# Expert tiles of the first layer: rows fetched through a table of tokens in place of rows scattered into sorted order

### What does this kernel compute?

```python
# first layer, feed-forward
logits = t @ switch_w + switch_b                # 4096 x 8
route_prob = softmax(logits); routes = argmax(route_prob)
for e in range(8):
    h = gelu(t @ w1[e] + b1[e])                 # 128 -> 512
    y = h @ w2[e] + b2[e]                       # 512 -> 128
    out = where(routes == e, y, out)
out = out * max(route_prob)
x = layernorm(x + out)
```

### What does the change do?

In the first layer the rows are stored in token order in a DRAM tensor whose row 0 is zero. VectorE splits each position into a tile and a row, and builds two kinds of one-hot matrices: the row within its tile, and the tile times the token's number plus one. TensorE adds up the products of 32 pairs of them, which gives a table, 128 rows by 40 tiles, of the token in every place (0 where there is none). From it come the indices with which GpSimd fetches rows (up to eight tiles ahead into a ring of eight) and those with which it stores outputs (unused places go to dump rows). The store of one tile and the fetch of the tile eight on take turns. In the second layer the scatter stays; its loads use the ring of eight. The diff is cut to its core.

```diff
+XS_RING = 8
+LISTED = RTILES[0] + 1
+ONE_HOTS = 4
...
+        listing = [max_store[0][:, 0:P]] + [max_store[0][:, P + n * LISTED:P + (n + 1) * LISTED] for n in range(5)]
+        row_no, list_no, dump_no = listing[0:3]
+        fetch_at, put_at = (m.bitcast(I32) for m in listing[3:5])
+        token_no = listing[5][:, 0:TILES]
...
+        pos_tile = part(TILES).bitcast(I32)
+        pos_tilef, pos_row = part(TILES), part(TILES)
+        in_list, token_in = (part(TILES * LISTED).rearrange("p (t n) -> p t n", t=TILES) for _ in range(2))
+        in_row = v_all[:, :].rearrange("p (t n) -> p t n", t=TILES)
+        unused, dump_at = part(LISTED), part(LISTED)
...
-        xs, xsT = ([part(n) for p in range(2)] for n in (ROW, D))
+        xs = [part(ROW) for p in range(XS_RING)]
+        xsT = [part(D) for p in range(2)]
...
-                             x[:, g * BT:(g + 1) * BT, :]).then_inc(res_in[g], 16)
+                             x[:, g * BT:(g + 1) * BT, :]).then_inc(res_in, 16)
...
-            def expert_rows(l):
-                sp.wait_ge(scattered[l].sem, scattered[l].done(SLOTS[l] - 1))
...
-                def load(j, p):
-                    sp.wait_ge(xs_out[l].sem, xs_out[l].reuse(j))
-                    sp.dma_start(xs[p], xs_d[l][bass.ds(j * P, P), :]).then_inc(xs_in[l][p].sem, 16)
...
-                load(0, 0)
-                load(1, 1)
-                with sp.Fori(0, RTILES[l] // 2) as m:
-                    for p in range(2):
-                        load(2 * m + 2 + p, p)
+            sp.wait_ge(const_step, CONSTS)
+            sp.dma_start(x1_d[0:1, :], zeros[0:1, :]).then_inc(x1_stored, 16)
+            for g in range(BLOCKS):
+                sp.wait_ge(normed[0].sem, normed[0].done(g))
+                sp.wait_ge(first_normed[0].sem, first_normed[0].done(g))
+                sp.dma_start(x1_d[1 + g * BLOCK:1 + (g + 1) * BLOCK, :].rearrange("(t p) d -> p t d", p=P),
+                             xa_rows[:, g * BT:(g + 1) * BT, 0:D]).then_inc(x1_stored, 16)
...
+            def sorted_rows():
+                sp.wait_ge(scattered.sem, scattered.done(SLOTS[1] - 1))
...
+                def load(j, r):
+                    sp.dma_start(xs[r], xs_d[bass.ds(j * P, P), :]).then_inc(xs_in[1][r].sem, 16)
...
+                assert (RTILES[1] + 1) % XS_RING == 0
+                for r in range(XS_RING):
+                    load(r, r)
+                with sp.Fori(1, (RTILES[1] + 1) // XS_RING) as m:
+                    for r in range(XS_RING):
+                        sp.wait_ge(xs_out[1].sem, xs_out[1].done(XS_RING * (m - 1) + r))
+                        load(XS_RING * m + r, r)
...
-
-            def scatter(l):
-
-                for s in range(SLOTS[l]):
+            for to, pattern, base, step in ((row_no, [[1, P]], 0, 0), (list_no, [[1, LISTED]], 0, 0),
+                                            (token_no, [[P, TILES]], 1, 1), (dump_no, [[P, LISTED]], DUMP + 1, 1)):
+                nc.gpsimd.iota(to, pattern, base=base, channel_multiplier=step, allow_small_or_imprecise_dtypes=True)\
+                    .then_inc(numbered, 1)
+
+
+            def scatter():
+
+                for s in range(SLOTS[1]):
                     if s:
-                        pool.wait_ge(scattered[l].sem, scattered[l].done(s - 1))
+                        pool.wait_ge(scattered.sem, scattered.done(s - 1))
                         set_homes(s)
...
                     for t in range(TILES):
-                        nc.gpsimd.indirect_dma_start(xs_d[l], bass.IndirectOffsetOnAxis(pos[s][:, t:t + 1].bitcast(U32), 0),
-                                                     xa_rows[:, t, :], None).then_inc(scattered[l].sem, 16)
-
-            def store_experts(l):
+                        nc.gpsimd.indirect_dma_start(xs_d, bass.IndirectOffsetOnAxis(pos[s][:, t:t + 1].bitcast(U32), 0),
+                                                     xa_rows[:, t, :], None).then_inc(scattered.sem, 16)
+
+            def fetch_experts():
+
+                def fetch(j):
+                    if j >= XS_RING:
+                        pool.wait_ge(xs_turned[0].sem, xs_turned[0].done(j - XS_RING))
+                    pool.sem_inc(waited[1], 1)
+                    nc.gpsimd.indirect_dma_start(xs[j % XS_RING][:, 0:D], None, x1_d,
+                                                 bass.IndirectOffsetOnAxis(fetch_at[:, j:j + 1].bitcast(U32), 0))\
+                        .then_inc(xs_in[0][j % XS_RING].sem, 16)
+
+                def put(j):
+                    pool.wait_ge(y_ready[0].sem, y_ready[0].done(j))
+                    pool.sem_inc(waited[1], 1)
+                    nc.gpsimd.indirect_dma_start(ys_d, bass.IndirectOffsetOnAxis(put_at[:, j:j + 1].bitcast(U32), 0),
+                                                 ys[j % TILE_SET], None).then_inc(y_stored[0][j % TILE_SET].sem, 16)
+
+                for j in range(XS_RING):
+                    fetch(j)
+                pool.wait_ge(fetch_step, 4)
+                for j in range(RTILES[0]):
+                    put(j)
+                    if j + XS_RING < LISTED:
+                        fetch(j + XS_RING)
+
+            def store_experts():
+                l = 1
...
+            def list_tokens():
+
+                for t in range(TILES):
+                    if t == 0:
+                        pe.wait_ge(list_step, 2)
+                    if t % (TILES // ONE_HOTS) == 0:
+                        pe.wait_ge(row_step, 1 + t // (TILES // ONE_HOTS))
+                    last = mm(banks[2][:, 0:LISTED], in_row[:, t, :], token_in[:, t, :], start=t == 0, stop=t == TILES - 1)
+                last.then_inc(listed, 1)
+
...
-                def turn(j, p, fill):
-                    pe.wait_ge(xs_in[l][p].sem, xs_in[l][p].done(fill))
+                def turn(j, n, fill):
+                    r, p = n % XS_RING, n % 2
+                    pe.wait_ge(xs_in[l][r].sem, xs_in[l][r].done(fill))
                     pe.wait_ge(xs_out[l].sem, xs_out[l].reuse(j))
-                    nc.tensor.transpose(banks[p][:, 0:P], xs[p][:, 0:D], ident[:, :]).then_inc(xs_turned[l].sem, 1)
+                    nc.tensor.transpose(banks[p][:, 0:P], xs[r][:, 0:D], ident[:, :]).then_inc(xs_turned[l].sem, 1)
...
                 turn(1, 1, 0)
-                def tiles(m, count):
+                def tiles(m, rounds, odd, count):
+
...
                     for k in range(count):
-                        j, p = TILE_SET * m + 1 + k, (1 + k) % 2
+                        j, p, n = TILE_SET * m + 1 + k, (1 + k) % 2, TILE_SET * odd + k + 2
                         up(j, p)
-                        turn(j + 1, 1 - p, TILE_SET // 2 * m + k // 2 + 1)
+                        turn(j + 1, n, rounds + n // XS_RING)
                         down(j - 1, 1 - p, es[k])
                 sets, left = divmod(RTILES[l] - 1, TILE_SET)
-                with pe.Fori(0, sets) as m:
-                    tiles(m, TILE_SET)
-                tiles(sets, left)
+                with pe.Fori(0, sets // 2) as m:
+                    tiles(2 * m, m, 0, TILE_SET)
+                    tiles(2 * m + 1, m, 1, TILE_SET)
+                tiles(sets - 1, sets // 2, 0, TILE_SET)
+                tiles(sets, sets // 2, 1, left)
                 down(RTILES[l] - 1, 0, expert(RTILES[l] - 1)[0])
...
             rank(0)
+            list_tokens()
             experts(0)
...
                 assert steps[0] == PLACE_STEP[l], steps
+                if l == 0:
+                    step(ts(pos_tile, pos[0][:, :], 7, None, ALU.arith_shift_right))
+                    step(nc.vector.tensor_copy(pos_tilef, pos_tile))
+                    dve.wait_ge(numbered, 4)
+                    tt(in_list, list_no.unsqueeze(1).to_broadcast([P, TILES, LISTED]),
+                       pos_tilef.unsqueeze(2).to_broadcast([P, TILES, LISTED]), ALU.is_equal).then_inc(list_step, 1)
+                    step(stt(pos_row, pos_tilef, float(-P), r_posf, ALU.mult, ALU.add))
+                    dve.wait_ge(list_step, 1)
+                    tt(token_in, in_list, token_no.unsqueeze(2).to_broadcast([P, TILES, LISTED]), ALU.mult)\
+                        .then_inc(list_step, 1)
+                    for n in range(ONE_HOTS):
+                        own = slice(n * TILES // ONE_HOTS, (n + 1) * TILES // ONE_HOTS)
+                        tt(in_row[:, own, :], row_no.unsqueeze(1).to_broadcast([P, TILES // ONE_HOTS, P]),
+                           pos_row[:, own].unsqueeze(2).to_broadcast([P, TILES // ONE_HOTS, P]), ALU.is_equal)\
+                            .then_inc(row_step, 1)
...
+
+                if l == 0:
+                    dve.wait_ge(listed, 1)
+                    nc.vector.tensor_copy(fetch_at, banks[2][:, 0:LISTED]).then_inc(fetch_step, 1)
+                    ts(unused, banks[2][:, 0:LISTED], 0.5, None, ALU.is_lt).then_inc(fetch_step, 1)
+                    dve.wait_ge(fetch_step, 2)
+                    tt(dump_at, unused, dump_no, ALU.mult).then_inc(fetch_step, 1)
```

(37 more changed lines are left out.)

### Where does the old version spend its time?

How to read it: one execution, slowest core, us unless ns; L and a number is a source line. 1 busy time by engine, 2 the same in 40 slices (tenths; PEclk the granted TensorE clock), 3 DMA queues, 4 the chain that set the end, 5 groups by cost and what they waited for, 6 DMA issues and landing times.

```text
span 1470.1 us, 30098 instructions
## 1 busy us (share of the span) xinstructions
PE 1227.8 (84%) x9504; PEld 619.3 (42%) x9505; DVE 1046.1 (71%) x1867; ACT 864.9 (59%) x1427; POOL 378.1 (26%) x425
## 2 busy tenths in 40 slices
PE   6289999999999999999983199379997999899990
PEld 4022222222222222222252199245556433689970
DVE  7589999999999999999644055659997411345538
ACT  5158888888888888888872055432224433455543
POOL 5100000000000000000313544156660077344443
PEclk9579999999999999999995599679999899999995
DMA  5300000000000000004172122500000011122233
GB/s 164 116 23 23 22 12 16 23 23 23 24 23 23 14 12 23 23 24 171 59 158 61 49 60 61 199 3 0 1 0 1 2 52 50 42 61 61 64 101 111
DMA packets 54968, 72.68 MB, mean 49 GB/s; under 512 B 8556, under 2 KB 42604, under 8 KB 54360
## 3 DMA queue, kind: packets, MB, share of 16 engines
q1 hardware_dynamic: 45544, 50.12, 10.4%
q0 software_dynamic: 8464, 20.96, 5.3%
q10 hardware_dynamic: 864, 0.26, 0.1%
HBM read 41.66 MB, written 29.34 MB: 48 GB/s over the span
## 4 chain that ended last, share of the span: by engine, by line
PE 58%; ACT 16%; issue 10%; POOL 6%; DVE 6%; DMA 2%; SPq 1%; ACTq 1%; DVEq 0%; POOLq 0%
PE sums L800 14%; ACT xa L1129 11%; PE pair L953 8%; PE pair L770 7%; PE pair L823 7%; PE pair L964 5%; PE pair L1008 4%; PE pair L1042 3%; PE pair L1034 3%; POOL arena L715 3%; POOL sorted_rows L683 2%; DVE arena L1313 2%; ACT arena L1200 1%; ACT o_rows L1083 1%; PE turn L784 1%
## 5 line engine op out<-in xcount | busy, mean ns | idle before, releaser
L1313 DVE TENSOR_REDUCE arena<-pair 128x2 f32<-128x1024 f32 x512 | 610.2, 1220 | 48.6 <-PE pair L770 35.0
L1129 ACT ACTIVATE xa<-pair 128x1024 f32<-128x1024 f32 x512 | 519.8, 1022 | 110.9 <-PE pair L823 103.7
L800 PE MATMUL sums<-xa,arena 128*32 128x256 f32 x4096 | 327.9, 392 | 11.9 <-ACT o_rows L1083 9.5
L770 PE MATMUL pair<-arena 48*128 48x512 bf16 x1024 | 203.4, 395 | 46.9 <-DMA arena<-split_parts 20.4
L1200 ACT ACTIVATE arena<-pair,arena 128x128 f32<-128x128 f32 x440 | 125.8, 368 | 168.5 <-PE pair L953 163.8
L823 PE MATMUL pair<-arena 50*128 50x512 bf16 x1024 | 200.6, 388 | 2.2 <-DVE arena L1313 1.7
L800 PEld LDWEIGHTS sums<-xa,arena 128*32 128x32 f32 x4096 | 80.9, 108 | 155.8 <-issue 145.9
L691 POOL DMA_INDIRECT routed_outputs<-arena,home x110 | 105.7, 961 | 152.0 <-DVE arena L1515 148.5
L613 POOL CAST arena<-arena 128x16 bf16<-128x16 f32 x32 | 6.3, 196 | 510.9 <-DVE arena L1321 510.9
L953 PE MATMUL pair<-arena 128*128 128x128 f32 x880 | 123.4, 285 | 16.5 <-ACT arena L1200 13.5
L823 PEld LDWEIGHTS pair<-arena 50*128 50x128 bf16 x1024 | 49.1, 92 | 198.0 <-issue 119.8
(11 more groups left out here) (210 smaller groups left out, 1302.9 us busy)
## 6 DMA issues: line engine op xcount, KB each, us to landing
arena<-sorted_rows SPq DMA_DIRECT2D x112, 64.5 KB
sorted_rows<-xb POOLq DMA_DIRECT2D x4, 1548.0 KB, 14.2
arena<-split_parts SPq DMA_DIRECT2D x64, 96.0 KB
arena<-routed_outputs SPq DMA_DIRECT2D x24, 256.0 KB, 3.3
w_s<-in_w SPq DMA_DIRECT2D x2, 2064.0 KB, 7.9
arena<-split_parts SPq DMA_DIRECT2D x64, 64.0 KB
w_s<-in_w SPq DMA_DIRECT2D x2, 2048.0 KB, 12.6
split_parts<-xa SPq DMA_DIRECT2D x8, 384.0 KB, 3.7
```

Of the source, the lines that this page charges most:

```text
L770: last = mm(pairs[pair][:, u, :], q_rows[r][at, t, m * P:(m + 1) * P], k_rows[r][at, t, half * BLOCK:(half + 1) * BLOCK], start=True, stop ...
L800: last = mm(sums_bank[VPAD * h:VPAD * (h + 1), cols], v_quad[r][:, kt, h, :], probs[:, (2 * a + t) % 4, u, cols], start=kt == 0 and part = ...
L1129: nc.scalar.activation(probs[:, (2 * a + t) % 4, :, :].rearrange("p u n -> p (u n)"), pairs[score_pair(first, 2 * a + t)][:, :, :].rearran ...
L1313: nc.vector.tensor_reduce(half_max[r][:, m, 2 * t:2 * t + 2, half:half + 1], pairs[pair][:, :, :], AX.X, ALU.max, negate=True)\
```

### What were the times without the change?

| What | Before |
|---|---|
| device time, median of three | 1470.4 us (1469.16 to 1471.51) |
| the profiled execution | 1471.88 us, its span 1470.1 us |
| busy TensorE / VectorE / ScalarE / GpSimd | 84% / 71% / 59% / 26% |
| 785 to 796 us (routing): TensorE / VectorE / GpSimd busy | 2.05 / 8.30 / 0.15 us, clock 0.50 |
| 796 to 840 us (scatters): the same | 0.45 / 2.08 / 30.64 us, clock 0.50 |
| 840 to 926 us (39 tiles): the same | 80.03 / 41.62 / 35.74 us, clock 0.96 |
| 926 to 970 us (outputs combined): the same | 12.98 / 22.36 / 5.73 us, clock 0.53 |

### What happened to the run time?

New time over old: 0.994, so faster.

| | before | changed |
|---|---|---|
| device time, median of four | 1470.95 us (1469.16 to 1471.92) | 1462.26 us (1461.04 to 1463.35) |
| ratio to before, 95% interval | | 0.994 (0.9924 to 0.9955) |
| span of the profiled execution | 1470.1 us | 1459.1 us |
| its device time | 1471.88 us | 1461.68 us |

A second set of runs of the same kernel, on a chip on which before took 1470.65 us, gave 1460.82 us and 0.9928 (0.9911 to 0.9945). The change is faster by 9 to 10 us.

The account below looks back on a forecast made before the run. GpSimd was taken to bound the stretch from routing to the first layer's last store. Tiles starting some 21 us earlier, partly given back by a 2.6 us per tile loop, left about 9 us off: 1461 us, range 1454 to 1469.

Parts of the forecast that it names:

- That the table would stand near 814 us: First layer, after positions at 794.95 us: 5 us of VectorE before the first product, then 14 us for 32 products.
- That the number of columns would not alter the price at a given clock: Table products on TensorE: 0.52 us each at half clock, 0.27 us at full, with 8 columns as with 128.
- The step that put the clock's rise among these products: Table products on TensorE: 32 estimated at 14 us, at 0.52 us each at half clock and 0.27 us at full.
- That the tiles would start 21 us earlier: First layer's expert tiles: TensorE starts near 818 us instead of turning the first rows at 839.44, some 21 us earlier.
- That a store and a fetch would take 2.6 us of GpSimd per tile: First layer's tile loop: put and fetch at 1.26 us or slightly more each, 2.6 us per tile against 2.08 before.
- That the last store would end near 919 us: First layer's end: first put near 827 us, 32 pairs 83 us, last seven puts 9 us; 919 instead of 928.2.
- That the second layer would meet nothing new: After the first layer: what follows is unchanged in kind, and layer two's eight-deep ring meets no wait that showed before.
- the 9 us forecast: Whole kernel: about 9 us come off, giving 1461 us; faster by over 0.2% had chance 0.8.
- The strongest way to a slower kernel: First layer's loop: waits and semaphore steps stretch a pair to 3.1 us, kernel 1477 us; slower by over 0.2%: 0.11.

### Why was the prediction right, and where a step was not?

**The main cause of the outcome** is that 42 us from the positions to the last landed scatter (795 to 837.45 us) gave way to 19 us in which the table is built (795 to 813.6 us), less what a tile loop at GpSimd's pace takes back. TensorE turned the first rows at 817.6 us instead of 839.4, and the loop that follows took 99.7 us instead of 87.8. The net is 9.9 us at the last store, and the kernel went from 1470.95 to 1462.26 us. Both halves were shown by a run of their own. With the 32 products done twice the products took 13.65 us longer and the kernel 1474.2 us, beside 1472.4 us of before: the table lies on the path, with nothing to hide it. With the stores moved to SyncE's queue as plain transfers to consecutive rows (which leaves out the way back to token order), so that GpSimd issues one transfer per tile, the tiles went at 2.0 us each, the first outputs were weighted 14.5 us earlier and the kernel took 1444.5 us: GpSimd's issuing was the pace of the loop. In the changed kernel itself only 0.30 or 0.31 us lie between any two of its transfers there.

**That the table would stand near 814 us** (5 us of VectorE, then 14 us of products): it stood at 813.6, after 4.8 and 13.85 us. But the step was wrong inside, and the sum came out by luck. The prediction had each product at 0.52 us at the half clock and 0.27 us once the clock rose, and its 14 us need a clock that rises on the way. In fact each product took 0.43 us and the clock did not rise at all: it stayed at 0.50 through 13.85 us of products, and through 27.5 us when they were done twice. Two errors cancelled. The 0.52 came from a group of eight records (four products) that lasted 2.08 us, in which the last record's tail is counted; 64 records back to back took 13.85 us, 0.22 us each and 0.43 per product. The 0.27 is too long in the same way. At full clock, in the changed kernel's tiles, a group of eight records is given as 1.06 us, but the next starts 0.89 us after it, 0.22 us per product:
```profile
822.78 1.06 PE L1024 MATMUL pair<-w_s,arena 128*128 x8
823.67 1.06 PE L1013 MATMUL pair<-arena 128*128 128x128 f32 x8
```

That the number of columns would not alter the price at a given clock held, but the two groups it was read from differed in their clock too (8 columns at full, 128 at half). With the 32 products widened to 128 columns, 11 records fell into 2 us at half clock, as against 12 with 40 columns. The 64 weight loads of the narrow products took 13.73 of their 13.85 us, 0.21 us each, so the loads of the 128 weight columns filled that time. The Trainium skill, "TensorE: Matmul & The Clock Gate", section "LDWEIGHTS (loading the stationary operand)", says that a load's time goes by its columns and gives about 107 ns for 128 as its formula. Here eight loads in the expert tiles took 0.97 us at full clock, 121 ns each, and 1.78 us at half, 222 ns each, so the trace comes near the formula at full clock and shows the load to slow down with the clock.

What did move with the width of the products was the clock: with 128 columns it rose 5 to 6 us after the first of them, they took 9.98 us in all and the kernel 1455.1 us, beside 1460.8 for the changed kernel. The step that put the clock's rise among these products was true of wide ones and not of those that the kernel has.

**That the tiles would start 21 us earlier**: 21.8.

**That a store and a fetch would take 2.6 us of GpSimd per tile**: 2.60. The route to it was a guess with a margin for waits (two transfers of 1.26 us make 2.53). The waits cost nothing, the gap stayed at 0.30 us, and the margin was used up by the transfers themselves, 0.96 to 1.1 us each. The size was right, the reason for it was not.

**That the last store would end near 919 us**: 918.3 (it starts at 917.3). The first store went out 7.6 us after the first turn and not 8.9, and the last seven stores took 9.9 us and not 9, as the last waits 1.5 us for its tile. The early first store belongs to this execution: the clock rose to full 4.6 us after the first turn, before the change 7.2 us after it. With four fetches ahead instead of eight, the same up to there, it rose 7.7 us after the first turn and the first store went out 8.95 us after it.

**That the second layer would meet nothing new**: its tile loop became 1.9 us shorter, 146.5 us from first to last store instead of 148.4, so the 9 us forecast and the 9.9 us at the first layer's last store stand without it. Most of this is not shown to be an effect of the change. 1.1 us lie between the first and the fifth store of that loop, where the profile of before was at half clock for longer; the kernel before with TensorE's loop over eight tiles per round instead of four, and nothing else, was as quick as the changed one there (8.1 us for these four stores, 8.3 changed, 9.4 before). Over the next 56 stores that kernel took 118.6 us like before (118.7), the changed one 118.1: this 0.6 us may be the change's own, and nothing was run to show by which part of it.

**The strongest way to a slower kernel**, waits that stretch a store and a fetch to 3.1 us per tile and the kernel to 1477 us, did not come about, since a wait already met added nothing to the 0.30 us. Another such way, which the prediction did not name, lay near: with four fetches ahead instead of eight each tile took 3.57 us and the kernel 1504 us.

**What stays open.** The medians give 8.7 us and the profiled executions 10.2 (11.0 of span); the interval of the ratio, 6.6 to 11.2 us, holds all three. Part of the difference lies outside the span: device time exceeded it by 2.4 to 3.8 us in the four executions of the changed kernel and by 1.8 us in the profiled one of before. Why is not shown, and in the second set of runs it was 1.8 to 2.5 us. Moving the stores took 17.7 us off the median but 14.3 off the profiled span, which is that of the longest of its four executions (the others' spans were 1440.2 to 1443.1 us). The plain transfer's shorter landing (1.6 against 2.3 us) is a part that was not separated. TensorE's longer loop alone, on the kernel before, took 1469.8 us beside 1472.4; where these 2.6 us lie is not shown. And there is one profile of before, of an execution 0.9 us above its median, with a late clock in the second layer; that too can make the spans differ by more than the medians.

### What carries over to other kernels?

When work leaves a serial stretch and part of it enters a loop, add up what each engine issues per tile: here one more indirect transfer of about 1.3 us moved the loop from TensorE's 2.08 us to GpSimd's 2.60 and took back more than half of the gain. Count a prefetch's distance from the instruction that lets it go to the one that needs it, in every engine's order: the fetch stood behind a store, the store lagged the turn by two tiles, and so four ahead meant two. Read the price of a repeated instruction from its steady rate, not from the length of a short group, and do not count on a higher clock in a stretch whose instructions differ from those under which it was seen to rise. Before a difference between two profiles is put down to an edit, see where in the stretch it lies and whether the clocks are the same there.

### What did the runs show of the hardware?

- An indirect transfer of 128 rows of 512 bytes kept GpSimd for 0.94 to 1.1 us, fetch or store, plus 0.30 us before the next, with met waits in between or without them (the scatters of before: 0.95 to 1.06 us and 0.30). It landed 2.3 us (store) or 2.5 us (fetch) after issue; a plain 64 KB store by SyncE's queue took 1.6. The Trainium skill, "DMA: Bandwidth & Descriptors", section "Issuing engine by pattern", gives indirect transfers to GpSimd and calls the path of SyncE and ScalarE generally the faster one. The landings of the stores, 1.6 against 2.3 us, agree, though the one transfer is plain and the other indirect.
- 32 float32 products of 128x128 weights with 40 columns, back to back, ran at a granted clock of 0.50 (1.2 GHz) throughout, for 13.85 us, and 64 of them for 27.5 us. The same products with up to 128 columns saw the clock rise to 1.00 (2.4 GHz) after 5 to 6 us and ended 3.9 us sooner. It was back at 0.50 within 3 us of their end at 809.7 us.
- Turning TensorE's loop 8 times instead of 17 over the second layer's 71 tiles made the waits ahead of each fourth store short and long in turn but left 56 stores at 118.6 us (118.7 before).
- In the expert tiles, with 128 columns throughout, the clock rose from 0.50 to 1.00 between 4.6 and 7.9 us after the first rows were turned: 4.6 and 4.8 us in the two profiles of the changed kernel, 5.0 with the products done twice, 5.2 with them widened, 7.7 with four fetches ahead and 7.9 with the stores moved, each with TensorE idle for 4 us ahead of the tiles, and 7.2 and 7.0 in the kernel before and in the one with the longer loop, with TensorE idle for 50 us. Executions with the same instructions on TensorE differ by 3 us here, so such a difference between two profiles need be no effect of a change.
